# Gated delta rule layer: block inverses kept at their own width, turned on VectorE

**Trace summary.** One profiled execution on the slowest core, in us unless ns is written; L12 is line 12 of the kernel. 1 busy time (PEld: TensorE's weight loads), 2 busy tenths in 40 slices (PEclk: granted clock), 3 DMA queues, 4 the chain that ended last, 5 costly groups with the idle time before them and its releaser, 6 DMA issues.

```text
span 788.3 us, 14378 instructions
## 1 busy us (share of the span) xinstructions
PE 680.3 (86%) x4502; PEld 592.3 (75%) x4502; DVE 622.3 (79%) x2067; ACT 445.3 (56%) x1483; POOL 428.1 (54%) x426
## 2 busy tenths in 40 slices
PE   5448999989889989798899998988998989298875
PEld 5347778778778878787697877887987878298875
DVE  3778989898979898989798989887989875445554
ACT  2324584848464858474748584746485767433221
POOL 3255575746565747565657574656475753434222
PEclk9669999999989999999999998999899999689997
DMA  7000000010000000100000000000000300000000
GB/s 268 4 1 28 2 14 16 1 41 0 2 27 2 2 27 1 42 0 2 27 2 4 25 1 2 0 2 0 1 2 2 160 2 2 1 1 14 15 8 21
DMA packets 5100, 15.19 MB, mean 19 GB/s; under 512 B 800, under 2 KB 2848, under 8 KB 4512
## 3 DMA queue, kind: packets, MB, share of 16 engines
q1 hardware_dynamic: 5024, 14.26, 5.4%
HBM read 13.21 MB, written 1.05 MB: 18 GB/s over the span
## 4 chain that ended last, share of the span: by engine, by line
PE 60%; DVE 24%; POOL 6%; issue 5%; ACT 3%; DMA 1%; POOLq 0%; ACTq 0%; SPq 0%; DVEq 0%
PE bank L489 9%; DVE zprod L1073 9%; PE bank L449 8%; PE bank L520 6%; PE bank L477 5%; PE bank L470 5%; DVE zsub L1077 5%; PE bank L716 4%; POOL sub L1402 3%; PE bank L578 3%; PE bank L624 3%; PE bank L585 3%; PE bank L508 2%; PE bank L703 2%; PE bank L498 2%
## 5 line engine op out<-in xcount | busy, mean ns | idle before, releaser
L1047 DVE SCALAR_TENSOR_TENSOR conv<-bank,w_conv,conv 128x256 f32<-128x256 f32 x288 | 130.5, 480 | 8.0 <-ACT conv L763 3.4
L1073 DVE TENSOR_TENSOR zprod<-sub,zsub 128x20 f32<-128x20 f32 (+15 forms) x512 | 111.7, 258 | 26.5 <-POOL sub L1402 26.5
L1425 POOL TENSOR_TENSOR HT<-zsub,cst 128x512 f32<-128x512 f32 x32 | 38.2, 1216 | 149.7 <-DVE zsub L1077 149.7
L489 PEld LDWEIGHTS bank<-HT,W 128*128 128x128 f32 x768 | 91.6, 192 | 10.4 <-issue 5.7
L489 PE MATMUL bank<-HT,W 128*128 128x64 f32 x768 | 91.4, 272 | 1.5 <-DVE W L1062 1.5
L763 ACT ACTIVATE conv<-bank,w_conv 128x256 f32<-128x256 f32 x96 | 45.2, 473 | 80.0 <-PE bank L449 79.8
L449 PE MATMUL bank<-xs_hi,w_hi 128*128 128x264 f32 x192 | 66.1, 344 | 20.5 <-DVE v_tok L1193 15.2
L1077 DVE TENSOR_REDUCE zsub<-zprod 128x4 f32<-128x20 f32 (+15 forms) x512 | 76.5, 188 | 0.0
L1402 POOL TENSOR_TENSOR sub<-coef 128x1024 f32<-128x1024 f32 x32 | 61.8, 1930 | 0.0
L1386 POOL TENSOR_TENSOR DT<-DT,cst 128x512 f32<-128x512 f32 x32 | 48.6, 1536 | 24.1 <-ACT DT L851 24.1
L879 ACT ACTIVATE gated<-gated,rms 128x128 f32<-128x128 f32 x128 | 39.2, 388 | 33.8 <-POOL rms L1392 33.8
(11 more groups left out here) (173 smaller groups left out, 2131.0 us busy)
## 6 DMA issues: line engine op xcount, KB each, us to landing
w_raw<-wqkvT SPq DMA_DIRECT2D x4, 768.0 KB, 4.6
wg_raw<-wgT SPq DMA_DIRECT2D x4, 512.0 KB, 3.9
wo_raw<-owT SPq DMA_DIRECT2D x4, 512.0 KB, 4.1
x_T<-xT SPq DMA_DIRECT2D x1, 1032.0 KB, 5.1
x_res<-xtok SPq DMA_DIRECT2D x2, 512.0 KB, 6.4
ff_all<-wgateT SPq DMA_DIRECT2D x1, 1024.0 KB, 4.7
ff_all<-wupT SPq DMA_DIRECT2D x1, 1024.0 KB, 6.8
ff_all<-wdownT SPq DMA_DIRECT2D x1, 1024.0 KB, 9.7
```

The costliest lines, as they stand in the source:

```text
L489: last = mm(bankH[b][:, h * HALF:(h + 1) * HALF], lhsT=W[:, lv, b, h], rhs=halves(HT[:, b, h:h + 1], lv, 1), start=True, stop=True)
L1047: stt(out=conv[:, m], in0=view[:, :, HALO - i:XW - i], scalar=w_conv[:, bj * TILES + m, TAPS - 1 - i:TAPS - i], in1=conv[:, m], op0=ALU.mu ...
L1073: tt(out=zprod[:, b, :, 0:t + 1], in0=sub[:, b, :, t, 0:t + 1], in1=zsub[:, b, :, 0:t + 1], op=ALU.mult).then_inc(z_prod.sem, 1)
```

**Starting point.**

| | before |
|---|---|
| median of 3 runs | 794.63 us (788.88 to 795.23) |
| profiled execution, its own time | 790.12 us |
| its span | 788.3 us |
| TensorE busy (matmul) | 680.3 us, 86% |
| TensorE weight loads | 592.3 us, 75% |
| VectorE busy | 622.3 us, 79% |
| ScalarE busy | 445.3 us, 56% |
| GpSimd busy | 428.1 us, 54% |
| mean granted TensorE clock | 0.939 |
| chain that ended last | PE 60%, DVE 24%, POOL 6%, issue 5%, ACT 3% |

**Computes.**

```python
def step(Sstate, inp):
    q_t, k_t, v_t, a_t, b_t = inp
    Sstate = Sstate * a_t[..., None, None]
    v_pred = jnp.einsum('bhk,bhkv->bhv', k_t, Sstate)
    delta = (v_t - v_pred) * b_t[..., None]
    Sstate = Sstate + jnp.einsum('bhk,bhv->bhkv', k_t, delta)
    o_t = jnp.einsum('bhk,bhkv->bhv', q_t, Sstate)
    return (Sstate, o_t)
...
o = o * jax.lax.rsqrt(jnp.mean(o * o, axis=-1, keepdims=True) + EPS) * out_norm_w
o = o * jax.nn.silu(g)
return o.reshape(B, S, H * DV) @ o_w.T
...
x = _layernorm(x + _L0_attn_ref(x, ...), axis=-1)
x = _layernorm(x + _L0_ffn_ref(x, ...), axis=-1)
```

**Change tried.** The three full turns and the masked spreading of the 16x16 blocks go. The inverses are kept as compact rows `C0` (16 wide), `C1` (32 wide), `C2` (64 wide) for each of the 8 pairs of batch row and head. Levels 0 and 1 are turned by VectorE's 32x32 transpose; level 2 by a 64x64 transpose on TensorE. The products of the last level use 64 rows; its negation goes to ScalarE. The substitution handles both batch rows in one instruction.

```diff
-                def turn_h(lv, chain):
+                def turn_h():
                     for b in range(B):
...
-                            last = pe.transpose(bankY[b][:, h * P:(h + 1) * P], HT[:, b, h], ident)
+                            last = pe.transpose(bankY[b][0:HALF, h * HALF:(h + 1) * HALF], C2[0:HALF, b, h],
+                                                ident[0:HALF, 0:HALF])
...
                 def join_y(lv, chain):
+                    width = GRP * LEVELS[lv]
+                    z_turned.wait(pe, chain, lv + 1)
...
+                        hn = Hs[lv][:, b * GRP:(b + 1) * GRP, 0:LEVELS[lv]]
+                        last = mm(bankY[lv][:, b * width:(b + 1) * width].rearrange("p (h n) -> p h n", h=GRP),
+                                  lhsT=gram[chain % 2][:, b, lv], rhs=hn, start=True, stop=True)
+                    last.then_inc(gh_ready.sem, 1)
...
                 def join_h(lv):
+                    comp = (C0, C1)[lv]
...
+                            last = mm(bankH[lv][:, c0:c0 + m], lhsT=W[:, lv, b, h], rhs=comp[:, b, h],
+                                      start=True, stop=True)
...
+                def join_y2():
...
+                        mm(bankY[b][HALF:P, 0:GRP * HALF], lhsT=gram[p][0:HALF, b, 2, HALF:P],
+                           rhs=Hb[:, b].rearrange("p h n -> p (h n)"), start=True, stop=True).then_inc(gh_ready.sem, 1)
+                def join_h2():
...
+                            last = mm(bankH[b][:, h * HALF:(h + 1) * HALF], lhsT=W[HALF:P, 2, b, h],
+                                      rhs=C2[HALF:P, b, h], start=True, stop=True)
...
-                if run:
-                    turn_h(1, chain)
...
-                if build is not None:
-                    turn_h(0, build)
...
+                def keep_first(lv):
+                    dst, src = ((C1, C0), (C2, C1))[lv]
...
+                    fn(heads(dst)[:, :, 0:LEVELS[lv]], heads(src), ACT.Copy, scale=in_first(lv)).then_inc(first_kept.sem, 1)
+                def keep_joined(lv):
+                    m = LEVELS[lv]
+                    ht_joined.wait(act, chain, lv + 1)
+                    fn(heads((C1, C2)[lv])[:, :, m:2 * m],
+                       bankH[lv][:, 0:B * GRP * m].rearrange("p (n w) -> p n w", w=m), ACT.Copy).then_inc(comp_done.sem, 1)
...
+                def negate_y2(b):
+                    gh_ready.wait(act, chain, 2 + b + 1)
+                    fn(W[HALF:P, 2, b, :, 0:HALF], bankY[b][HALF:P, 0:GRP * HALF].rearrange("p (h n) -> p h n", h=GRP), ACT.Copy,
+                       scale=-1.0)\
+                        .then_inc(w2_done.sem, 1)
...
                 def join_w(lv):
...
+                    tt(out=heads(W[:, lv]).rearrange("p c (g t m) -> p c g t m", t=2, m=m)[:, :, :, 0, :],
+                       in0=bankY[lv][:, 0:B * GRP * m].rearrange("p (c m) -> p c m", m=m).unsqueeze(2)
+                       .broadcast_to([P, B * GRP, n, m]),
+                       in1=in_pair(lv).unsqueeze(1).unsqueeze(3).broadcast_to([P, B * GRP, n, m]),
+                       op=ALU.mult).then_inc(w_done.sem, 1)
+                def turn_z(lv, step):
...
+                    nc.vector.transpose(Hs[lv], src).then_inc(z_turned.sem, 1)
                 def substitute(first, end):
                     for t in range(first, end):
-                        for b in range(B):
-                            if t:
-                                z_done.wait(dve, build, (t - 1) * B + b + 1)
-                            tt(out=zprod[:, b, :, 0:t + 1], in0=sub[:, b, :, t, 0:t + 1], in1=zsub[:, b, :, 0:t + 1],
-                               op=ALU.mult).then_inc(z_prod.sem, 1)
-                        for b in range(B):
-                            z_prod.wait(dve, build, t * B + b + 1)
-                            nc.vector.tensor_reduce(zsub[:, b, :, t + 1], zprod[:, b, :, 0:t + 1], AX.X, ALU.add)\
-                                .then_inc(z_done.sem, 1)
+                        if t:
+                            z_done.wait(dve, build, t)
+                        tt(out=zprod[:, :, :, 0:t + 1], in0=sub[:, :, :, t, 0:t + 1], in1=zsub[:, :, :, 0:t + 1],
+                           op=ALU.mult).then_inc(z_prod.sem, 1)
+                        z_prod.wait(dve, build, t + 1)
+                        nc.vector.tensor_reduce(zsub[:, :, :, t + 1], zprod[:, :, :, 0:t + 1], AX.X, ALU.add)\
+                            .then_inc(z_done.sem, 1)
...
                 if build is not None:
                     silu(kvT[bp_][:], 0, 2, 1)
+                if run:
+                    turn_z(1, chain)
+                if build is not None:
                     taps("q0")
...
-                    join_w(2)
...
                     substitute(BLK - 3, BLK)
+                    turn_z(0, build)
...
-                        tt(out=HT[:, b, :, 0:HALF], in0=HT[:, b, :, 0:HALF], in1=DT[:, b, :, 0:HALF], op=ALU.mult)\
-                            .then_inc(ttf_done.sem, 1)
+                    tt(out=heads(HT)[0:HALF, :, 0:HALF], in0=heads(C2)[0:HALF], in1=heads(DT)[0:HALF, :, 0:HALF], op=ALU.mult)\
+                        .then_inc(ttf_done.sem, 1)
...
-                        z_done.wait(pool, build, B * BLK)
-                        delta_ready.wait(pool, build - 1, b + 1)
-                        tt(out=HT[:, b].rearrange("p h (k t) -> p h k t", t=BLK),
-                           in0=zsub[:, b, :, 1:].unsqueeze(2).broadcast_to([P, GRP, NB, BLK]),
-                           in1=blockdiag.rearrange("p (k t) -> p k t", t=BLK).unsqueeze(1).broadcast_to([P, GRP, NB, BLK]),
-                           op=ALU.mult).then_inc(hx_done.sem, 1)
```

More of the change, by code:

```diff
@@ L50 @@
 C_NSEL = C_SEL + BLK
-C_ALL = C_NSEL + BLK
+C_NM = C_NSEL + BLK
+C_FM = C_NM + 6
+C_ALL = C_FM + 2
 T_EG, T_EDEC, T_ETOT, T_LGH, T_LGL, NT = 0, 1, 2, 3, 4, 5
@@ L86, in constants @@
     out[:, C_SEL:C_SEL + BLK] = r[:, None] % BLK == np.arange(BLK)[None]
-    out[:, C_NSEL:] = -out[:, C_SEL:C_SEL + BLK]
+    out[:, C_NSEL:C_NSEL + BLK] = -out[:, C_SEL:C_SEL + BLK]
+    for lv, m in enumerate(LEVELS[:2]):
+        n = P // (2 * m)
+        c0 = C_NM + 4 * lv
+        out[:, c0:c0 + n] = -((r[:, None] // (2 * m) == np.arange(n)[None]) & (r % (2 * m) >= m)[:, None]).astype(np.float32)
+        out[:, C_FM + lv] = r % (2 * m) < m
     return out
@@ L182, in build_program @@
         Hn = sb("Hn", B, GRP * HALF)
+        C1 = sb("C1", B, GRP, 2 * BLK)
+        C2 = sb("C2", B, GRP, 4 * BLK)
         W = sb("W", 3, B, GRP, P)
@@ L234, in build_program, with heads, in_pair, in_first @@
         blockdiag = lmask[:, 3, :]
-        def halves(x, lv, which):
-            return x.rearrange("p h (k t m) -> p (h k) t m", t=2, m=LEVELS[lv])[:, :, which, :]
+        def heads(x):
+            return x.rearrange("p b h n -> p (b h) n")
+        def in_pair(lv):
+            n = P // (2 * LEVELS[lv])
+            return cst[:, C_NM + 4 * lv:C_NM + 4 * lv + n]
+        def in_first(lv):
+            return cst[:, C_FM + lv:C_FM + lv + 1]
+        C0 = zsub[:, :, :, 1:1 + BLK]
+        Hs = [Hn[:].rearrange("p b n -> p (b n)")[:, 0:B * GRP * 2 * BLK].rearrange("p (n w) -> p n w", w=2 * BLK)] * 2
+        Hb = Hn[0:HALF].rearrange("p b (h n) -> p b h n", h=GRP)
         def tcol(t, b, step, h):
@@ L256, in build_program @@
         su = {n: sem("su_" + n) for n in (
-            "gb", "z", "abs", "exp", "exp1", "ln", "lg0", "lg", "lgr", "lgh", "lgl", "beta", "cum", "tab", "w", "pw", "one",
+            "gb", "z", "abs", "exp", "exp1", "ln", "lg0", "lg", "lgr", "lgh", "lgl", "beta", "cum", "tab", "w", "pw", "one", "ht",
             "strict")}
@@ L276, in build_program @@
             sig("tap0_done", 6), sig("tanh_done", 3), sig("ktok_done", 1), sig("coef_done", 2))
-        qss_done, dexp_done, gtanh_done, hn_copied, ht_done = (
-            sig("qss_done", 2), sig("dexp_done", 2), sig("gtanh_done", 2), sig("hn_copied", 6), sig("ht_done", 4))
+        qss_done, dexp_done, gtanh_done, hn_copied, comp_done = (
+            sig("qss_done", 2), sig("dexp_done", 2), sig("gtanh_done", 2), sig("hn_copied", 2), sig("comp_done", 2))
+        first_kept = sig("first_kept", 2)
+        w2_done = sig("w2_done", 2)
         dl_done, qs_done, ot_done, osq_done = sig("dl_done", 2), sig("qs_done", 2, CARRIED), sig("ot_done", 2), sig("osq_done", 2)
@@ L459, in emit @@
                     bp_, bj = build % 2, group(build)
-                def turn_h(lv, chain):
+                def turn_h():
                     for b in range(B):
[L464 to L468, removed]
+                        first_kept.wait(pe, chain, 2)
+                        comp_done.wait(pe, chain, 2)
@@ L475, in join_y @@
+                    if lv == 0:
+                        s_done.wait(pe, chain - 1, 2)
                     for b in range(B):
-                        hn_copied.wait(pe, chain, lv * B + b + 1)
-                        mm(bankY[b][:, 0:GRP * HALF], lhsT=gram[chain % 2][:, b, lv], rhs=Hn[:, b], start=True, stop=True)\
```

(110 more changed lines are left out.)

36 lines of the change are left out of this document (13 added, 23 removed).

**Effect.** The kernel now needs 7.2% more time.

The changed kernel took 849.61 us (median of 4 runs, 846.71 to 852.17) against 792.42 us for the kernel before on the same chips: ratio 1.0723, 95% interval 1.0656 to 1.079. It is 57 us slower.

A forecast was written before the change was run, and what follows sets the result against it. TensorE and VectorE were taken to bind together. Coefficients 1.9 us sooner, substitution with its turn 1.15 us longer: 0.75 us net a step, 12 us in 16 steps, rounded to 11, giving 784 us, range 768 to 799.

The forecast's parts named there:

- the work saved on TensorE: Turns and Gram matrix products on TensorE: 3.0 us a step saved, not all of it to be cashed.
- the cost of the second 32x32 turn: On VectorE: about 0.35 us for the turn, plus probably 0.7 us waiting for ScalarE's copy of the joined half.
- the coefficients, and so the substitution, about 1.9 us sooner: GpSimd's coefficients, which start VectorE's substitution at the step's end, were to be ready about 1.9 us sooner each step.
- a way to the other side: Second turn before q taps waits over 0.7 us, TensorE's clock falls: half a microsecond more a step, 803 us; slower side 0.16.
- The wait at the second turn: In VectorE's order, probably 0.7 us of waiting for ScalarE's copy of the joined half.
- Turns and Gram products: On TensorE: two of three 0.87 us turns go, the third halves; first two Gram products lose about 0.43 us each.
- products with W: TensorE's products that extend the inverse: to stay at 1.73 us a level, since they load as many weights.
- The first 32x32 turn: On VectorE, with the substitution: about 0.35 us added, estimated from elements.
- The merged substitution: VectorE, one operation for both batch rows: 0.31 us against 0.26 late, no change early; plus 0.8 us a step.

**Why the prediction was wrong.**

The prediction was 784 us, some 11 us under the 794.6 us then known; the kernel took 849.6 us against 792.4 us. It took the work saved on TensorE for time on the path, and put the cost of the second 32x32 turn (a transpose by VectorE, in blocks of 32x32) at a third of a microsecond and 0.7 us of waiting.

- **The step that failed: "the coefficients, and so the substitution, about 1.9 us sooner".** They came 2.4 us later (ready 29.47 instead of 27.10 us after the step's start, mean of twelve steps). TensorE's saved work, 3.0 us, was taken for time on the path since TensorE had no gap there. But its projections need banks that VectorE's taps (the convolution's products) and Gram masks must have read. In the kernel before, the q1 projection starts 0.06 us after the Gram masks end, in each of the twelve steps; the turn of 0.87 us that was saved there had only filled a wait. VectorE was busy 17.68 of the first 18.80 us of a step, and its order k and v taps, q0 taps, Gram masks, q1 taps, W sets when the second join, the decay mask and GpSimd's coefficients can start. With VectorE's additions eased as far as tried (second turn moved behind the Gram masks, batch rows substituted separately) the W of the second level came at 14.00 us, before at 13.98. With TensorE's gaps filled as well the coefficients were ready 0.24 us sooner than before (26.86 us). That is what was left of the forecast 1.9 us.
- **Main cause of the 57 us: the second 32x32 turn stands in VectorE's order ahead of the q0 taps and waits for ScalarE's copy, and with TensorE's work gone the waits behind it bring TensorE's clock down to 0.59.** The taps started 1.8 us later. Moving the turn behind the Gram masks gave back 15.8 us, and 15.3 us more came back when TensorE's remaining gaps were filled with idle turns, whose results nobody uses (818.5 us). Taking the substitution's batch rows apart as well gave another 11.6 us (806.9 us). Some 15 us remain, most of them at the kernel's two ends. The order of these steps matters: each share is what was left when it was removed. That a wait at this place costs by itself is shown in the kernel before: a wait for ScalarE's copy ahead of the q0 taps, with no turn, cost 30 us (820.8 against 790.7 us), though that wait was longer, 2.8 against 1.0 us, and the clock there stayed at 0.94.
- **The clock was named only as a way to the other side, with 803 us; it is a large part of the result.** The mean granted clock 10 to 15 us into the step fell from 1.00 (2.4 GHz) to 0.59, for the most part the lower level of 1.2 GHz, after TensorE had waited 1.8 us for the q0 taps and 0.3 to 1.2 us for the Gram masks. Filling just these gaps in the changed kernel, with 24 unused turns a step, gave 10.8 us back (838.9 us) and the clock 1.00. The Trainium skill, page "TensorE: Matmul & The Clock Gate", section "What's actually happening", says that the throttled state is the default and activity releases it; by that rule the trace agrees, as more work made the kernel faster.
- **The wait at the second turn, put at 0.7 us, was mis-sized.** It was 1.0 us in ten of the sixteen steps, 1.4 to 2.4 us in five, the first step of each group among them, and 5.4 us in the last; turn and wait together delayed the taps 1.8 us in the mean, where 0.35 and 0.7 us had been forecast.
- **The sizes that held.** Turns and Gram products shrank as forecast (0.87 us gone twice, a product from 0.86 to 0.39 us), and products with W kept their time: the 16 matmuls with 16 moving columns took 1.85 us on the chain, with 64 columns 1.73. The Trainium skill, page "TensorE: Matmul & The Clock Gate", section "LDWEIGHTS (loading the stationary operand)", says that the load time goes by the operand's columns, not its rows. The trace agrees: a load of 128 rows and 128 columns took 192 ns, one of 64 rows and 128 columns, in the last join, 188 ns, and one of 64 and 64, in the turn that is left, 108 ns. The first 32x32 turn delayed `v_tok` 0.37 us, forecast 0.35. The merged substitution cost 0.50 to 0.63 us a step in the three pairs of traces that differ in it alone, forecast 0.8.
- **Not forecast: start and end.** Of the span's 61.1 us, 11.5 arose before the fourth step and 7.7 behind the last `v_tok`, where no projections fill TensorE's waits: in the first 17 us there its clock is 0.75, before 1.00. With turn moved, rows apart and gaps filled, the twelve steps are within 0.25 us of before (39.60 against 39.35), and 6.8 and 7.7 us still stand at the two ends. In that kernel the clock of the first 17 us behind the last `v_tok` was 0.60. In one that differs from it only by a small VectorE operation placed earlier it was 0.90, and the end cost 4.0 us instead of 7.7. So about half of the end's loss goes with the clock, by one trace of each; what makes the other half was not tried.

**What to carry to other kernels.**

An engine without gaps in a stretch is not yet the one that sets its length: look whether a second engine is as full and hands it its buffers, and how soon after each handover the first one starts. Then take the saving only up to that engine's slack. An operation moved onto the full engine has to be placed by when its input is ready, since its wait holds up all that stands behind it; here that wait and what followed it outweighed 3 us of TensorE's work saved in each step. Where the saved work was what kept TensorE busy through waits, its removal can cost clock: compare the granted clock of the stretch before crediting the saving.

**What the hardware showed that was not expected.**

- Merging two independent chains of small operations made them slower. Behind a pair of 64-element products the next operation starts 0.26 to 0.27 us after the pair's start, behind one of 128 elements 0.33 us; behind a pair of 12 elements 0.21 us, behind one of 24 elements 0.22. The two operations of a pair overlap; in the merged chain each waits for the one before it.
- A 128x8 `tensor_scalar` took 1.82 us, and a 128x8 product 2.98 us, until GpSimd ran out of back-to-back instructions. The Trainium skill, page "SBUF — State Buffer", section "Who interferes with whom", says that a VectorE instruction with two SBUF inputs contends with a GpSimd instruction that reads SBUF, that a `tensor_scalar` can run in a two-port mode and then contends too, and that whoever issues first has the shared ports for its whole instruction. The trace agrees as to the first GpSimd instruction that each met. By that rule the product, started at 466.58 us, should have run when the one of 1.28 us ended at 467.21; it was kept out through the next one too (2.36 us, started 467.17) and ended at 469.56.
- Taking work off GpSimd lengthened the first substitution. Before, GpSimd waited for the last sum with its spreading; now it goes on to the next step's decay operands at 41.41 us, and VectorE's products are held up: the first substitution took 10.4 us from its first product to `v_tok`, before 7.3. VectorE in the kernel with the second turn late and the rows apart, then GpSimd in the same run:

```profile
42.70 0.85 DVE L1150 TENSOR_TENSOR zprod<-sub,zsub 128x8 f32<-128x8 f32 x2
43.70 0.86 DVE L1150 TENSOR_TENSOR zprod<-sub,zsub 128x12 f32<-128x12 f32 x2
44.72 0.87 DVE L1150 TENSOR_TENSOR zprod<-sub,zsub 128x16 f32<-128x16 f32 x2
45.74 0.27 DVE L1150 TENSOR_TENSOR zprod<-sub,zsub 128x20 f32<-128x20 f32 x2
```

```profile
41.41 1.04 POOL L1440 TENSOR_TENSOR Lh<-tabs,cst 128x512 fp32r<-128x512 f32 x1
...
44.41 1.05 POOL L1440 TENSOR_TENSOR Ll<-tabs,cst 128x512 fp32r<-128x512 f32 x1
```

The pairs fall back to 0.27 us once GpSimd is through at 45.46 us; the kernel before has 0.25 to 0.27 us for these same four.
